# A recommender tower on one core: W1 loaded ahead of W2, the split of the context weight moved behind group 0's operands, the fills of R placed between V's banks, no dummy matmuls ahead of the first blocks, fields parted 13, 7 and 6, and one more table pair looked up on TensorE

## What was changed

W1's load is issued ahead of W2's, and DVE adds W1's halves ahead of the context's split. The context weight has a buffer of its own; its load is issued behind group 0's first gathers, and DVE splits it behind group 0's operands and the one-hots of group 1. ScalarE's fills of R for parts 1 and 2 move from behind V's last bank to between V's banks, the parts of fields go from 13, 11, 2 to 13, 7, 6, the 12 dummy matmuls ahead of group 0's blocks go, and fields 13 and 17 of group 2 are looked up by TensorE in place of two gathers.

```diff
-PARTS = ((0, NH), (NH, NF - 2), (NF - 2, NF))
+PARTS = ((0, NH), (NH, NH + Q1), (NH + Q1, NF))
-OH_AT = ((5, 11, 11), (3, 5), (3, 5, 11))
-WARM_CTX, WARM_MIX, WARM_T = 20, 4, 12
+OH_AT = ((5, 11, 11), (3, 5, 11), (3, 5, 11))
+WARM_CTX, WARM_MIX = 20, 4
-            (2, 3, 5), (2, 8, 10),
+            (2, 3, 5), (2, 8, 10), (2, 13, 17),
...
-        wt1c_in = t_in[:, 4:8, :].rearrange("p j b -> p (j b)")
+        wt1c_pair = sb("wt1c_pair", [P, 2, D1])
+        wt1c_in = wt1c_pair[:, 1, :]
-        wt1c_rest = [t_in[:, 0:4, :].rearrange("p j b -> p (j b)"), wt1c_in]
+        wt1c_rest = [wt1c_pair[:, 0, :], wt1c_in]
...
+        R_FILL_AT = [at[b] for b in (("v_in", 0, 4), ("v_in", NH + 4, 4), ("v_in", NF - 1, 1))]
...
+            sp.dma_start(w1[:, :, :], a["L0_rec_W1"]).then_inc(w1_in, 16)
             sp.dma_start(w2t[:, :, :], a["L0_rec_W2"]).then_inc(w2_in, 16)
-            sp.dma_start(w1[:, :, :], a["L0_rec_W1"]).then_inc(w1_in, 16)
...
-            sp.dma_start(wt1c_in[:, :], a["ctx_rows"]).then_inc(wt1c_loaded, 16)
+            sp.wait_ge(gathered[0][0], 16 * rows_of(0, *PARTS[0]))
             sp.dma_start(octet[0:OR, OH_FIRST:NP, :, :], a["octet_ids"][:, OH_FIRST:NP, :, :]).then_inc(octet_rest, 16)
             load_tables(OH_A, small_a_in)
+            sp.dma_start(wt1c_in[:, :], a["ctx_rows"]).then_inc(wt1c_loaded, 16)
...
-            dve.memset(t_ac[P // 4:HALF, :, :], 0.0).then_inc(gap_zeroed, 1)
+            dve.wait_ge(w1_in, 16)
+            dve.tensor_tensor(w1ab, ...)            # and w1x, moved up from behind the context's split
             dve.wait_ge(ctx_loaded, 16)
...
-            def squares(c):
-                return dve.tensor_tensor(lc(c, 0, NH), sgt[c], lc(c, SGL, NH), ALU.mult)
+            def squares(c, o=0, w=NH):
+                return dve.tensor_tensor(lc(c, o, w), sgt[c][:, :, o:o + w], lc(c, SGL + o, w), ALU.mult)
...
                 dve.wait_ge(singles_out, 3 * g + 2)
+                squares(1, 0, Q1)
                 products(1, inner[:Q1 - 1])
                 take_part(g, 2)
                 dve.wait_ge(singles_out, 3 * g + 3)
-                squares(1)
+                squares(1, Q1, Q2)
...
+            dve.memset(t_ac[P // 4:HALF, :, :], 0.0).then_inc(gap_zeroed, 1)
             one_hot()
-            split_wt1c_high()
             mixed_terms(0)
-            split_wt1c_low()
             mixed_terms(1)
...
             one_hot_of(1, 2, 7)
+            split_wt1c_high()
+            split_wt1c_low()
...
-            keep_warm(WARM_T, bank_of("t", 3), bank_free("t", 3))
...
             for n in range(EARLY, len(pre)):
-                if n == at[("v_in", 0, 4)]:
-                    fill_r(0, 0)
+                if n in R_FILL_AT:
+                    fill_r(0, R_FILL_AT.index(n))
                 take_out(n)
-            fill_r(0, 1)
-            fill_r(0, 2)
```

More of the change, by code:

```diff
@@ L383, in _ @@
             dve.memset(w1xc[:, NX:HALF], 0.0)
-            dve.memset(t_ac[P // 4:HALF, :, :], 0.0).then_inc(gap_zeroed, 1)
+            dve.wait_ge(w1_in, 16)
+            dve.tensor_tensor(w1ab, w1[:, 0:NH, NH:NF], w1[:, NH:NF, 0:NH].rearrange("p v u -> p u v"), ALU.add)
+            for c in range(2):
+                o = c * NH
+                last = dve.tensor_tensor(w1x[c].rearrange("p (u v) -> p u v", v=Q2), w1[:, o:o + Q1, o + Q1:o + NH],
+                                         w1[:, o + Q1:o + NH, o:o + Q1].rearrange("p v u -> p u v"), ALU.add)
+            last.then_inc(w1_ready, 1)
             dve.wait_ge(ctx_loaded, 16)
@@ L397, in _ @@
                 dve.wait_ge(ctx_split, 2 * n + 3)
[L399 to L405, removed]
             dve.wait_ge(w1_ready, 1)
```

## The program it belongs to

```python
e = jnp.stack([tbl_0[ids[:, 0]], ..., tbl_25[ids[:, 25]]], axis=1)      # [512, 26, 32]
def cin(x_prev, x0, W, b):
    return jnp.einsum('bik,bjk,hij->bhk', x_prev, x0, W) + b[None, :, None]
x1 = cin(e, e, W1, b1)                       # W1 [128, 26, 26]
x2 = cin(x1, e, W2, b2)                      # W2 [128, 128, 26]
z = jnp.sum(jnp.concatenate([x1, x2], axis=1), axis=-1)                 # [512, 256]
h = jnp.concatenate([z, dense_ctx], axis=1)                             # dense_ctx [512, 16]
h = jnp.maximum(h @ W_top1 + b_top1, 0.0)                               # 272 -> 512
h = jnp.maximum(h @ W_top2 + b_top2, 0.0)                               # 512 -> 256
y = h @ W_top3                                                          # 256 -> 1
```

## The kernel as it stood

| what | value |
|---|---|
| time, median of 3 | 148.97 us |
| profiled execution | 148.75 us |
| its span | 146.9 us |
| PE busy in the span | 139.2 us (95%) |
| DVE busy | 99.8 us (68%) |
| ACT busy | 68.5 us (47%) |
| POOL busy | 82.5 us (56%) |
| shares of the chain that ended last | PE 63%, DVE 19%, DMA 6%, SPq 5%, ACT 3% |
| first matmul of group 0's blocks starts at | 45.44 us |
| PE busy, 92.0 to 107.4 us | 15.40 of 15.40 us |

### Profiler output for the unedited kernel

How to read it: one execution, slowest core, us unless ns; L and a number is a source line. 1 busy time by engine, 2 the same in 40 slices (tenths; PEclk the granted TensorE clock), 3 DMA queues, 4 the chain that set the end, 5 groups by cost and what they waited for, 6 DMA issues and landing times.

```text
span 146.9 us, 5379 instructions
## 1 busy us (share of the span) xinstructions
PE 139.2 (95%) x2323; PEld 126.2 (86%) x2323; DVE 99.8 (68%) x338; ACT 68.5 (47%) x165; POOL 82.5 (56%) x92
## 2 busy tenths in 40 slices
PE   5999998999989989998999999999999999999994
PEld 5989964677778879997888999997999998899992
DVE  6878399999992389999948999716999980000000
ACT  0939970355385584005356800445840237880042
POOL 3778778777777777777777777777770000000000
PEclk9999999999999999999999999999999999999999
DMA  6977436730000142100001431000422000032000
GB/s 107 390 195 178 146 137 215 218 89 13 18 12 18 18 77 72 40 13 18 18 9 18 89 81 21 13 18 18 64 60 60 0 0 4 15 65 73 1 0 1
DMA packets 8825, 9.56 MB, mean 65 GB/s; under 512 B 2913, under 2 KB 7807, under 8 KB 8497
## 3 DMA queue, kind: packets, MB, share of 16 engines
q1 hardware_dynamic: 5566, 7.81, 17.5%
q0 software_dynamic: 2688, 1.38, 6.6%
q10 hardware_dynamic: 548, 0.04, 0.3%
HBM read 8.18 MB, written 1.04 MB: 63 GB/s over the span
## 4 chain that ended last, share of the span: by engine, by line
PE 63%; DVE 19%; DMA 6%; SPq 5%; ACT 3%; issue 2%; DVEq 0%; ACTq 0%
PE h2y L760 12%; PE ring L716 7%; PE ring L724 6%; PE h2y L765 6%; DMA t_in<-in_ctx_rows 6%; DVE l L564 5%; PE ring L695 5%; PE ring L744 4%; PE h2y L814 4%; SPq L320 3%; PE ring L682 3%; PE ring L717 3%; DVE r L556 2%; PE ring L640 2%; DVE vh_in L454 2%
## 5 line engine op out<-in xcount | busy, mean ns | idle before, releaser
L359 POOL DMA_INDIRECT emb<-in_tbl,idx x84 | 81.6, 972 | 26.9 <-issue 25.3
L760 PE MATMUL h2y<-t_in,v_in 128*128 128x128 f32 x208 | 24.1, 276 | 0.0
L760 PEld LDWEIGHTS h2y<-t_in,v_in 128*128 128x128 f32 x208 | 23.7, 192 | 0.2
L926 ACT COPY t_in<-ring 128x416 f32<-128x416 f32 x32 | 15.2, 533 | 12.7 <-PE ring L717 12.7
L716 PEld LDWEIGHTS ring<-r,l 64*64 64x64 f32 x512 | 16.5, 134 | 3.8 <-issue 1.4
L716 PE MATMUL ring<-r,l 64*64 64x52 f32 x512 | 18.3, 220 | 1.4 <-DVE l L564 0.7
L717 PE MATMUL ring<-r,l 64*64 64x52 f32 x512 | 18.4, 220 | 0.0
L717 PEld LDWEIGHTS ring<-r,l 64*64 64x64 f32 x512 | 16.5, 134 | 0.0
L564 DVE TENSOR_TENSOR l<-sg_b,l 128x192 f32<-128x192 f32 (+5 forms) x72 | 16.2, 298 | 0.0
L941 ACT ACTIVATE z<-h2y,kb 128x128 f32<-128x128 f32 x4 | 1.5, 367 | 31.6 <-PE h2y L765 31.6
L564 DVE TENSOR_TENSOR l<-sg_a,l 128x192 f32<-128x192 f32 (+5 forms) x72 | 15.8, 297 | 0.0
(11 more groups left out here) (143 smaller groups left out, 237.6 us busy)
## 6 DMA issues: line engine op xcount, KB each, us to landing
w2t<-in_L_rec_W SPq DMA_DIRECT2D x1, 1664.0 KB, 7.2
emb<-in_tbl,idx POOLq DMA_INDIRECT x84, 2.6
wt<-in_W_top SPq DMA_DIRECT2D x2, 512.0 KB, 8.1
small_tbl<-in_tbl SPq DMA_DIRECT2D x8, 125.0 KB
octet<-in_octet_ids SPq DMA_DIRECT2D x1, 1000.0 KB
gram_scratch<-t_in SPq DMA_DIRECT2D x4, 169.0 KB
gram<-gram_scratch SPq DMA_DIRECT2D x4, 126.0 KB
w<-in_L_rec_W SPq DMA_DIRECT2D x1, 338.0 KB
```

The costliest lines, as they stand in the source:

```text
L359: pool.indirect_dma_start(out=emb[:, g, f * K:(f + 1) * K], out_offset=None, in_=a[f"tbl_{f}"][:, :], in_offset=bass.IndirectOffsetOnAxis( ...
L760: last = pe.matmul(z2p, v_in[:, j, :], t_in[:, j, :], start=(start and j == 0), stop=(stop and j == NF - 1))
L926: act.copy(t_in[:, :, :].rearrange("p j (t q) -> p j t q", q=4)[:, :, t0:t0 + BLK, 2 * h:2 * h + 2], ps[:, 0:BLK * 2 * NF].rearrange("p (t ...
```

## A guess before measuring

TensorE was taken to bound most of the span, with two stretches ahead of group 0's blocks hanging on other engines. The sum -2.2 + 1.1 + 0.3 = -0.8 us gave 148.2 us, range 146.9 to 149.6 us.

## Measured

The edit saved 1.1% of the run time.

The kernel took 147.83 us (median of 20 runs), the kernel before 149.00 us beside it (20 runs). The ratio is 0.9893 with a 95% interval of 0.9873 to 0.9914, so about 1.6 us shorter (1.3 to 1.9); the two medians alone lie 1.17 us apart. One run of the kernel after, at 148.93 us, counts as slow and is left out of the ratio. The forecast was 148.2 us, 0.8 us shorter. The profiled execution took 146.88 us with a span of 145.1 us; that of before took 148.75 us with 146.9 us.

The account below looks back on a forecast made before the run.

Parts of the forecast that it names:

- the dummies: Ahead of group 0's blocks: the 12 dummies lie beside ScalarE's fill and cost nothing; no term in the sum.
- Main cause: Ahead of group 0's blocks: waits on DVE and ScalarE shrink, first block at 43.2 us, 2.2 us sooner.
- ScalarE's last two fills of R: Behind V's last bank, 3.14 us: part 1's goes between banks; the last, about 1.45 us, follows the last but one.
- second mixed sums: On DVE, just behind the mix copies: start near 20.4 us, 2.5 us sooner; TensorE gains only its 1.06 us.
- The moved split: On DVE: the context weight's split fits the 5 us of idle ahead of group 1's picks.
- The eleventh pair: One more look-up on a busy TensorE, about 1.1 us given back.
- larger one-hots: One-hots of groups 2 and 3, which release a look-up, grow by a fifth: 0.3 us given back.
- strongest rival: Without dummies TensorE idles nearly 3 us, its clock falls for the first blocks: some 3 us longer, about 150.5 us; slower 0.20.
- W1's place: Ahead of the mix: changes little, as dummies and context transposes hold TensorE until the mix begins.

## Looking back

### Why the prediction was right, and where it missed

The forecast was 0.8 us shorter. The ratio of the runs (0.9893) puts the measured gain at 1.6 us, the medians (149.00 and 147.83 us) at 1.17 us. Direction and main cause were right. That the number came near is in part luck: with ten dummy matmuls ahead of group 0's blocks the change gave 1.9 and 2.3 us on two chips (ratios 0.9873 and 0.9848), over twice the forecast, and taking the dummies out, which the sum put at nothing, gave part of that back.

- **Main cause.** Group 0's first block starts 2.41 us sooner, at 43.03 us in place of 45.44 us; 2.2 us had been forecast. Two terms make it. DVE no longer waits for the context weight's load, nor splits it, ahead of the mixed sums: with load and split put back the first block started 1.29 us later and the kernel took 148.89 us in place of 147.55 us. And one of ScalarE's last two fills of R stands between V's banks: with both put back behind them the first block started 1.01 us later and the kernel took 148.69 us in place of 147.55 us. (These three kernels, the one at 147.55 us too, hold ten dummy matmuls ahead of the blocks.) The second mixed sums began at 20.37 us, as forecast (20.4 us); of DVE's 2.5 us TensorE got 1.19 us, since it had other work until 25 us. The moved split fits DVE's idle time ahead of group 1's first pick, as forecast: that wait went from 5.11 to 1.96 us.
- **The eleventh pair**, forecast at 1.1 us lost plus 0.3 us for larger one-hots, is a loss: with ten pairs and two more gathers the kernel took 146.54 us in place of 147.55 us, both with ten dummies. In the traces of these two the look-up lengthened its stretch by 0.90 us and the one-hots theirs by 0.29 us. Without the pair, and with the dummies, the rest of the change took 146.54 us where the kernel before took 149.38 us on that chip.
- **A step that missed: 0.3 us for larger one-hots, taken off the gain as if nothing else changed on their way.** The cost was sized rightly (0.29 us), yet from the first block to the look-up that needs the one-hots it is 27.70 us after against 27.79 us before. DVE won as much back on its way: the copy of group 1's single fields waited 0.46 us for TensorE before, and not at all after.
- **The step that was left out of the sum: the dummies.** The forecast said of the 12 dummies beside ScalarE's fills that they "cost nothing", and put their removal at nothing. Of leaving them in that was true; of taking them out it was not. After, TensorE is idle for 2.69 us ahead of the blocks. In 17 of the 25 runs behind the ratios of the unchanged kernel after the mean granted clock was 0.988, and never in the 36 runs of kernels with ten dummies there. In the one execution that was profiled with the fall, the clock was 0.50 (1.2 GHz) from 45 to 47 us; counted from the first block, group 1's first pick came 0.9 us later and group 1's product with V 1.5 to 1.7 us later than in traces without a fall. The Trainium skill, TensorE: Matmul & The Clock Gate, Part 1, says of this gate that "the default state is throttled, and activity releases the throttle"; this trace agrees, with 0.50 behind the idle time, and so does the trace with dummies in it, at 1.00. Another trace of the kernel after kept 1.00 over the same 2.69 us. The forecast's strongest rival had this mechanism but priced it at 3 us. On one chip the kernel took 148.11 us without dummies and 147.32 us with them, 0.79 us.
- **What stays open.** In the traces at the full clock the first block (-2.41 us), the stretch to the first look-up among group 1's blocks (-0.09 us) and the stretch from there to group 1's product with V (+1.29 us) make -1.21 us at that product. Of the 1.29 us the runs with and without the eleventh pair account for 0.90 us; the rest has no cause given. The span ends 1.8 us sooner. The other 0.6 us lie in groups 2 and 3, where the chain from group 1's product to group 3's takes 47.3 to 48.6 us in eight traces. With the dummies alone, the same work there, it took 47.72 us in one trace and 48.47 us in the other, against 47.42 us after and 48.06 us before, so no cause is given for them. Where the clock fell in the runs that were not profiled is not shown. Nor is it shown that the fall alone makes the dummies' 0.79 us: on that chip the three runs of the kernel after without a fall (147.75 to 148.11 us) were no shorter than the three with it, while in the 19 runs behind the first ratio the runs without it were shorter (median 146.64 us against 147.94 us). The parts of 7 and 6 and W1's place were not run alone.

### What to carry to other kernels

When an engine's list holds a wait for a load that nothing near it needs, look at what stands behind it: here 2.5 us of DVE became 1.2 us on TensorE, because TensorE had only 1.06 us of idle to give back. Work that gates the next stage can go between the copies of the stage before, as the fill of R does (1.01 us here), and one more look-up on an engine that is nearly always busy cost about 1 us. When the wait that dummies filled shrinks without vanishing, keep as many as fit into what is left, in a bank that is free by then: ten did here, and none of those runs shows a fall of the clock.

### What the hardware showed beyond that

The fall of the clock is not certain: the same program with the same idle stretch of 2.69 us kept 1.00 in one profiled execution and fell to 0.50 in another, and the fall came behind the start of the first block and not at it, by about 1.4 us (an estimate: 0.77 as the mean of the microsecond from 44 us puts the fall near 44.5 us).

The blocks of the last group vary by themselves. From group 2's product with V to group 3's it took 22.06 us to 23.44 us in eight traces with the same matmuls there. Part of it is time in which TensorE waits for nothing that the profile shows ("issue"); in the chain of the kernel with the dummies (23.41 us):

```profile
122.69 0.25 issue
...
126.29 0.63 issue
```

The execution of the kernel after with the fall has no such piece above 0.01 us in that stretch and took 22.06 us. A single trace against another can therefore be off by 1 us, as much as any single term here.
